# Gated chunk attention with an FFN gate: the output kept with tokens on the partitions, a one-pass transpose, one gate product, and an earlier LayerNorm apply

**Profile.** One profiled execution on the slowest core, in us unless ns is written; L12 is line 12 of the kernel. 1 busy time (PEld: TensorE's weight loads), 2 busy tenths in 40 slices (PEclk: granted clock), 3 DMA queues, 4 the chain that ended last, 5 costly groups with the idle time before them and its releaser, 6 DMA issues.

```text
span 1004.2 us, 17894 instructions
## 1 busy us (share of the span) xinstructions
PE 954.6 (95%) x5820; PEld 785.8 (78%) x5820; DVE 843.5 (84%) x1336; ACT 749.8 (75%) x3097; POOL 592.4 (59%) x511
## 2 busy tenths in 40 slices
PE   5899999999999999999999999999999999999995
PEld 5588787887878888787887878888787887878884
DVE  4389898888988889898888989888898888989896
ACT  4786877777786786877778786786877778787761
POOL 1274675756566574674756566474674756566482
PEclk9999999999999999999999999999999999999998
DMA  4132222223132132222123132132223213122121
GB/s 113 44 106 85 75 85 95 64 86 116 44 117 85 44 117 85 76 84 103 67 75 116 44 117 85 46 114 85 82 78 106 70 70 116 47 103 85 57 93 53
DMA packets 40988, 83.67 MB, mean 83 GB/s; under 512 B 3512, under 2 KB 32576, under 8 KB 32704
## 3 DMA queue, kind: packets, MB, share of 16 engines
q1 hardware_dynamic: 40896, 82.53, 23.5%
HBM read 77.80 MB, written 4.72 MB: 82 GB/s over the span
## 4 chain that ended last, share of the span: by engine, by line
PE 79%; ACT 10%; DVE 3%; POOL 2%; issue 2%; DMA 2%; SPq 1%; POOLq 0%; ACTq 0%; DVEq 0%
PE PJ L411 30%; PE OUT L453 11%; PE SC L556 11%; PE OUT L461 8%; PE SC L441 4%; ACT vp L701 4%; POOL att L1114 2%; ACT xn L618 2%; PE BK L433 2%; ACT wqk_in L687 2%; PE MI L400 1%; PE MI L404 1%; PE MI L382 1%; PE MI L396 1%; DVE total L988 1%
## 5 line engine op out<-in xcount | busy, mean ns | idle before, releaser
L687 ACT ACTIVATE wqk_in<-PJ 128x128 f32<-128x128 f32 x1024 | 271.8, 298 | 12.6 <-PE PJ L411 9.4
L687 ACT ACTIVATION_READ_ACCUMULATOR wqk_in<-PJ 128x1 f32 x1024 | 233.2, 231 | 0.0
L1114 POOL TENSOR_TENSOR att<-own,inv_total 64x512 f32<-64x512 f32 x64 | 94.9, 1483 | 169.8 <-DVE inv_total L990 169.8
L411 PE MATMUL PJ<-w_hi,xT_hi 128*128 128x512 f32 x384 | 183.6, 478 | 11.8 <-ACT wqk_in L687 11.6
L411 PE MATMUL PJ<-w_lo,xT_hi 128*128 128x512 f32 x384 | 151.8, 395 | 0.0
L411 PE MATMUL PJ<-w_hi,xT_lo 128*128 128x512 f32 x384 | 151.6, 395 | 0.0
L1081 POOL TENSOR_TENSOR wo_in<-p_q,q_decay 128x512 f32<-128x512 f32 x96 | 127.0, 1341 | 37.8 <-DVE p_q L939 37.8
L939 DVE TENSOR_TENSOR p_q<-p_raw,factors 128x512 f32<-128x512 f32 x128 | 116.3, 949 | 28.8 <-DMA factors<-factors_hbm 28.4
L1092 POOL TENSOR_TENSOR v_lo<-wv_in,v_hi 128x512 fp32r<-128x512 f32 x96 | 124.8, 1319 | 18.3 <-ACT v_hi L640 18.3
L556 PEld LDWEIGHTS SC<-xT,p_q 128*128 128x128 f32 x1024 | 124.1, 192 | 9.7 <-DVE p_q L939 3.4
L453 PEld LDWEIGHTS OUT<-attT,vp 128*128 128x128 f32 x1024 | 125.2, 193 | 6.4 <-issue 1.0
(11 more groups left out here) (146 smaller groups left out, 1931.5 us busy)
## 6 DMA issues: line engine op xcount, KB each, us to landing
factors<-factors_hbm SPq DMA_DIRECT2D x64, 1024.0 KB, 4.7
xs<-in_x SPq DMA_DIRECT2D x16, 256.0 KB, 5.1
y<-in_x SPq DMA_DIRECT2D x16, 256.0 KB, 2.9
out<-y SPq DMA_DIRECT2D x16, 256.0 KB, 2.3
factors_hbm<-factorsT SPq DMA_DIRECT2D x64, 8.0 KB, 1.3
wqk_in<-in_Wq SPq DMA_DIRECT2D x1, 512.0 KB, 4.5
wqk_in<-in_Wk SPq DMA_DIRECT2D x1, 512.0 KB, 5.8
wo_in<-in_Wo SPq DMA_DIRECT2D x1, 512.0 KB, 4.2
```

Source lines behind the costliest of these rows:

```text
L411: last = pe.matmul(pb[:, :], lhsT, rhs, start=(i == 0), stop=(i == len(hi_lo_pairs) - 1))
L687: last = act.activation(squared[:, k * HB + i, :], PJ[k % 2][:, i * D:(i + 1) * D], ACT.Square, accum_out=ssq[b][:, k * HB + i:k * HB + i ...
L1114: pool.tensor_tensor(att[b][CH:P, :, CH:P], own[b][CH:P, :, :], inv_total[b][CH:P, :].rearrange("p (h o) -> p h o", o=1) .broadcast_to([CH ...
```

**Starting point.**

| | before |
|---|---|
| time, median of 3 (us) | 1007.3 (1005.5 to 1007.84) |
| the profiled execution's own time (us) | 1006.0 |
| its span (us) | 1004.2 |
| granted TensorE clock, share of full | 0.997 |
| TensorE matmul busy (us) | 954.6 (95%) |
| VectorE busy (us) | 843.5 (84%) |
| ScalarE busy (us) | 749.8 (75%) |
| GpSimd busy (us) | 592.4 (59%) |
| TensorE in the chain that ended last | 79% of the span |

**Computes.**

```python
xn = layernorm(x)
q, k, v = (xn @ W.T per head for W in (Wq, Wk, Wv))      # 8 heads
g = sigmoid(xn @ Wg.T + bg)                              # one gate per token and head
q = rms_norm(q) * qk_gain;  k = rms_norm(k)
scores = where(tril, q_chunk @ k_chunk.T, -inf) / sqrt(128)
y_in = softmax(scores) @ v_chunk
gamma = exp(sum over the chunk of log(g))                # one per chunk and head
# over the chunks:  y_cross = q_n @ state;  state = state * gamma_n + k_n.T @ v_n
s = (y_in + y_cross) @ Wo.T
xr, xk = mu * xn + (1 - mu) * xn shifted by one token    # mu_r, mu_k
ffn = sigmoid(xr @ W_r.T) * (square(relu(xk @ W_k.T)) @ W_v.T)
out = x + s * silu(ffn)
```

**Change tried.** OUT gets tokens on the partitions: `attend` and `cross` swap their two operands, and so do the `r` and `v` products of the FFN, each done in four pieces of 128 tokens. `finish` and its semaphore are gone; VectorE multiplies OUT with the gate and adds the residual from SBUF. `factorsT_stage` uses a transpose instead of a product with the identity; in tile 0 it comes after the product of the first half of v (on TensorE) and its copy (on ScalarE). The three gate sums are one product of an all-ones matrix with a `log_g` that holds three kinds of rows, zero where a kind has none. In tile 0 `xn_stage` (the four LayerNorm passes of the next sequence) stands ahead of the exp instead of after the second copy of v, and `shift_stage` follows the statistics directly.

```diff
@@ TensorE
             def gate_stage(s):
                 pe.wait_ge(logg_ready, s + 1)
-                for kind in range(3):
-                    last = pe.matmul(MI[:, kind * NT * H:(kind + 1) * NT * H], span[:, kind, :],
-                                     log_g[:, :, :].rearrange("p j h -> p (j h)"), start=True, stop=True)
-                last.then_inc(gates_filled, 1)
+                pe.matmul(MI[:, 0:3 * NT * H], all_ones[:, :], log_g[:, :, :, :].rearrange("p k j h -> p (k j h)"),
+                          start=True, stop=True).then_inc(gates_filled, 1)

             def r_stage(s):
-                pe.matmul(MI[:, :], small_wT[:, 0:D], xr[:, :], start=True, stop=True).then_inc(r_filled, 1)
+                for j in range(NT):
+                    last = pe.matmul(MI[:, j * D:(j + 1) * D], xr[:, j * P:(j + 1) * P], small_wT[:, 0:D],
+                                     start=True, stop=True)
+                last.then_inc(r_filled, 1)
...
             def factorsT_stage(b, count):
                 pe.wait_ge(rms_ready, count)
-                pe.matmul(BK[1][0:NR, 0:P], rms[b][:, :], ident[:, :], start=True, stop=True)\
+                pe.transpose(BK[1][0:NR, 0:P], rms[b][:, :], ident[:, :])\
                     .then_inc(factorsT_filled, 1)
...
                 if j == 0:
-                    need(pe, y_ready, s)
+                    need(pe, sg_ready, s)
...
-                    last = pe.matmul(OUT[:, j * P:(j + 1) * P], vp[j % 2][:, h * D:(h + 1) * D],
-                                     attT[j % 2][:, h, :], start=(j == 0 and h == 0), stop=(h == H - 1))
+                    last = pe.matmul(OUT[:, j * D:(j + 1) * D], attT[j % 2][:, h, :],
+                                     vp[j % 2][:, h * D:(h + 1) * D], start=(j == 0 and h == 0), stop=(h == H - 1))
...
-                    last = pe.matmul(OUT[:, j * P:(j + 1) * P], state[:, h, :], p_dec[:, h, :],
+                    last = pe.matmul(OUT[:, j * D:(j + 1) * D], p_dec[:, h, :], state[:, h, :],
                                      start=(h == 0), stop=False)
...
-            def finish(s):
-                pe.wait_ge(sg_ready, s + 1)
-                for j in range(NT):
-                    last = pe.transpose(OUT[:, j * P:(j + 1) * P], sgT[:, j * P:(j + 1) * P], ident[:, :])
-                last.then_inc(outT_filled, 1)
...
                     if j == 0:
                         r_stage(s)
-                        if s > 0:
-                            finish(s - 1)
-                        factorsT_stage((j + 1) % 2, g + 2)
...
                             project(np_, nj, job(s, j, v_at(s, j) + half), (4 + half,))
+                        if j == 0 and half == 0:
+                            factorsT_stage((j + 1) % 2, g + 2)
                         if j < NT - 1:
                             increment(s, j, half)
@@ ScalarE
-                act.activation(decay[par][:, :, :, :].rearrange("p k j h -> p (k j h)"), MI[:, n:3 * n], ACT.Exp)\
-                    .then_inc(decay_ready, 1)
+                act.activation(decay[par][:, 0, :, :].rearrange("p j h -> p (j h)"), MI[:, n:2 * n], ACT.Exp)
+                act.activation(decay[par][0:CH, 1, :, :].rearrange("p j h -> p (j h)"), MI[0:CH, 2 * n:3 * n],
+                               ACT.Exp).then_inc(decay_ready, 1)
...
-                    if nxt:
+                    if nxt and j > 0:
                         factorsT_stage(nb, g + 2)
...
                     if j in V_BEFORE_EXP and nxt:
                         v_stage(nb, job(s, j, v_at(s, j)), 0, g)
+                    if j == 0:
+                        factorsT_stage(nb, g + 2)
+                        if not last_s:
+                            xn_stage(s + 1, 1 - par)
                     act.wait_ge(shifted_ready, g + 1)
                     act.activation(own[j % 2][:, :, :], own[j % 2][:, :, :], ACT.Exp, scale=SCALE)\
...
-                    if j == 0 and not last_s:
-                        xn_stage(s + 1, 1 - par)
@@ VectorE
             def gate_stage(s):
                 dve.wait_ge(zl1p_ready, s + 1)
-                dve.scalar_tensor_tensor(log_g[:, :, :], zb[:, :, :], 0.0, z_l1p[:, :, :], ALU.min, ALU.subtract)\
-                    .then_inc(logg_ready, 1)
+                for kind, rows in ((0, slice(0, CH)), (1, slice(0, P)), (2, slice(CH, P))):
+                    last = dve.scalar_tensor_tensor(log_g[rows, kind, :, :], zb[rows, :, :], 0.0, z_l1p[rows, :, :],
+                                                    ALU.min, ALU.subtract)
+                last.then_inc(logg_ready, 1)
...
                         if not last_s:
                             norm_stats(s + 1, 1 - par, x_loads(s, par))
+                            shift_stage(s + 1)
...
-                    if j == 0 and not last_s:
-                        shift_stage(s + 1)
...
                     if j == 0 and not first:
-                        dve.wait_ge(outT_filled, s)
+                        dve.wait_ge(sg_ready, s)
                         dve.wait_ge(residual_in, s * 16)
-                        dve.tensor_tensor(y_flat, OUT[:, :], y_flat, ALU.add)\
+                        dve.tensor_tensor(y_flat, sg[:, :], y_flat, ALU.add)\
                             .then_inc(y_ready, 1)
```

More of the change, by code:

```diff
@@ L79, in build @@
         ident16 = sb("ident16", [P, P], BF16)
-        span = sb("span", [P, 3, P])
+        all_ones = sb("all_ones", [P, P])
         woT = sb("woT", [P, H, D])
@@ L110, in build @@
         f_exp = sb("f_exp", [P, T])
-        gT = pair("gT", [P, T])
+        g_act = pair("g_act", [P, T])
         zb = sb("zb", [P, NT, H])
@@ L114, in build @@
         z_l1p = sb("z_l1p", [P, NT, H])
-        log_g = sb("log_g", [P, NT, H])
+        log_g = sb("log_g", [P, 3, NT, H])
         decay = pair("decay", [P, 2, NT, H])
         q_decay = pair("q_decay", [P, NT, H, 2])
-        sgT = sb("sgT", [P, T])
+        sg = sb("sg", [P, T])
         y = sb("y", [P, NT, D])
@@ L159, in build @@
         y_out = sem("y_out")
-        zeroed = sem("zeroed")
         consts_ready = sem("consts_ready")
@@ L199, in build @@
         fsig_done = sem("fsig_done")
-        gT_ready = sem("gT_ready")
+        g_ready = sem("g_ready")
         proj_filled = sem("proj_filled")
@@ L234, in build @@
         sg_ready = sem("sg_ready")
-        outT_filled = sem("outT_filled")
         y_ready = sem("y_ready")
@@ L403, in v_stage @@
                 pe.wait_ge(kact_ready, s + 1)
-                pe.matmul(MI[:, :], small_wT[:, 2 * D:3 * D], k_act[:, :], start=True, stop=True)\
-                    .then_inc(v_filled, 1)
+                for j in range(NT):
+                    last = pe.matmul(MI[:, j * D:(j + 1) * D], k_act[:, j * P:(j + 1) * P],
+                                     small_wT[:, 2 * D:3 * D], start=True, stop=True)
+                last.then_inc(v_filled, 1)
             def product(n, pb, hi_lo_pairs):
@@ L594, in _ @@
             attend(NSEQ - 1, 1, NT - 1)
-            finish(NSEQ - 1)
         @block.scalar
@@ L869, in silu_stage @@
                 dve.wait_ge(fsig_done, s * 2 + 2)
-                dve.tensor_tensor(gT[par][:, :], ffn[:, :], f_exp[:, :], ALU.mult).then_inc(gT_ready, 1)
+                dve.tensor_tensor(g_act[par][:, :], ffn[:, :], f_exp[:, :], ALU.mult).then_inc(g_ready, 1)
             def setup_stage(n):
@@ L901, in _ @@
             shift_stage(0)
-            dve.memset(span[:, :, :], 0.0).then_inc(zeroed, 1)
+            dve.memset(log_g[:, :, :, :], 0.0)
             for b in range(2):
                 dve.memset(q_decay[b][:, :, :, 0], 1.0)
[L906 to L909, removed]
+                dve.memset(decay[b][CH:P, 1, :, :], 1.0)
+            dve.memset(all_ones[:, :], 1.0).then_inc(consts_ready, 1)
             for b in range(2):
@@ L943, in run @@
                         dve.wait_ge(av_done, g)
-                        dve.wait_ge(gT_ready, s)
-                        dve.tensor_tensor(sgT[:, :], OUT[:, :], gT[1 - par][:, :], ALU.mult).then_inc(sg_ready, 1)
+                        dve.wait_ge(g_ready, s)
+                        dve.tensor_tensor(sg[:, :], OUT[:, :], g_act[1 - par][:, :], ALU.mult).then_inc(sg_ready, 1)
                     if j == 0:
@@ L1016, in _ @@
             dve.wait_ge(av_done, NSEQ * NT)
-            dve.wait_ge(gT_ready, NSEQ)
-            dve.tensor_tensor(sgT[:, :], OUT[:, :], gT[1][:, :], ALU.mult).then_inc(sg_ready, 1)
-            dve.wait_ge(outT_filled, NSEQ)
+            dve.wait_ge(g_ready, NSEQ)
+            dve.tensor_tensor(sg[:, :], OUT[:, :], g_act[1][:, :], ALU.mult).then_inc(sg_ready, 1)
+            dve.wait_ge(sg_ready, NSEQ)
             dve.wait_ge(residual_in, 16 * NSEQ)
-            dve.tensor_tensor(y_flat, OUT[:, :], y_flat, ALU.add).then_inc(y_ready, 1)
+            dve.tensor_tensor(y_flat, sg[:, :], y_flat, ALU.add).then_inc(y_ready, 1)
         @block.gpsimd
```

**Effect.** The kernel now needs 2.5% less time.

| | before | after |
|---|---|---|
| time, median of 4 runs (us) | 1007.57 | 982.42 (982.02 to 983.50) |
| ratio, with its 95% interval | 1 | 0.9747 (0.9731 to 0.9764) |
| span of the profiled execution (us) | 1004.2 | 981.7 |
| TensorE matmul busy (us) | 954.6 | 921.4 |
| VectorE busy (us) | 843.5 | 866.2 |

What follows compares the result with a forecast made beforehand. TensorE, busy for 95% of the span, was taken to bound the kernel. 0.85 us a sequence times 16 is 13.6 us, plus about 1.3 us at the end: together 15 us, giving 992.5 us, range 982 to 1003.

Steps and rivals of the forecast that it cites:

- the turn of the rms factors: Four turns per sequence on TensorE go from two passes to one: 0.12 us off each, 0.5 in all.
- the earlier shift: VectorE's shift, moved ahead in tile 0; the prediction gave no term for it.
- Gate sums: On TensorE, three gate sums become one product: 0.59 us to about 0.2, a gain of 0.4 us per sequence.
- Closing transposes and tile 0: Per sequence, four closing transposes leave TensorE, 0.44 us; tile 0 gains only about 0.25 us, its exp ending later.
- TensorE's wait for the squares: In tile 0, the 0.7 us wait goes, 11.6 us over the kernel, replaced mostly by the wait for GpSimd.
- the passes: In tile 0, ScalarE runs the LayerNorm passes, 1.64 us, ahead of the exp, which ends later.
- Tile 1: Its gain is one of the three turns outside tile 0, counted at 0.36 us together, 0.12 us each.
- Pieces of the r and v products: The r and v products keep their columns in four pieces: 0.05 us more each.
- The swapped operands of attend and cross: Attend and cross on TensorE only swap their two operands: no change in time.
- The end: The kernel's end loses one transpose step with its waits, about 1.3 us.
- The way to the other side: Later exp makes tile 0's transposes 1.0 us late: 16 us lost against 11 gained, 1011 us; slower by over 0.2%: 0.08.

**Why the prediction was right in its direction and too small in its size.**

A sequence is worked through in four tiles of 128 tokens; the time of a tile is here the median distance on TensorE from its third projection product to that of the next tile. The forecast of 992.5 us came with a range of 982 to 1003, and 982.4 us lies at its very edge. That it lies in it at all is luck: two errors of about 10 us each went against each other, the turn of the rms factors priced too low and the earlier shift priced at nothing. With the shift and the LayerNorm passes left late the same kernel took 972.9 us, outside the range.

**The main cause of the 25 us is the turn of the rms factors (`factorsT_stage`).** With that one line changed in the kernel before (a transpose instead of a product with the identity) the time was 985.5 us against 1008.8: 23 us. All the rest of the change, with the shift and the passes left late, takes another 13 us off, and moving those two ahead puts about 11 back. The changed kernel with the product put back took 994.2 us against 982.4. That is only half of the 23, because in two of the four tiles TensorE then waits less for other engines: tiles 2 and 3 of a sequence grew by 0.42 and 0.41 us, tiles 0 and 1 by nothing, and the waits for GpSimd and for the copy of vp shrank by 7.2 and 6.2 us over the kernel.

**The step that failed is the price of the turn.** The forecast took 0.12 us off each turn, one pass of 0.11 us out of two. The runs show 0.40. In the kernel before the product took 0.32 us for itself, and the three passes behind it took 0.88 us in the chain where three such passes elsewhere take 0.69. Both numbers could be read before: 0.32 is not two passes of 0.11, and the missing 0.10, and the longer neighbour, are time that a turn costs beyond its passes. With the same product widened to 128 stationary columns only 0.09 to 0.11 us a turn came back in tiles 2 and 3 (988.3 us in all). So the larger part was the cost of a 16-column product among 128-column ones, which the transpose, also with 16 columns, does not have. Why the product has it is not shown. In tiles 2 and 3 alone this is 0.56 us a sequence beyond the forecast, 9 us.

**Gate sums.** Three products became one. Forecast was a gain of 0.4 us a sequence; in the chain they went from 0.59 to 0.19, and tile 2 differs by 0.43 between the kernel with the transpose alone and the one with the whole change but a late LayerNorm. Right. No run had it alone. (The forecast's terms, 0.25 in tile 0, 0.36 for three turns and 0.4 here, less 0.1, add up to 0.91 us a sequence; it went on with 0.85.)

**Closing transposes and tile 0.** The forecast gave tile 0 a gain of only 0.25 us because the exp would be late. It was 0.42, so the sum there was close, but what it rested on was not. The forecast had the earlier LayerNorm end TensorE's wait for the squares (ScalarE's sums for the rms factors), have most of it replaced by a wait for GpSimd, and leave a little gain. The wait did go, from 11.6 to 1.1 us, but in tile 0 no wait for GpSimd came: TensorE waits there for ScalarE's copy of vp, which stands behind the late exp, and that wait grew by 12.7 us over the kernel:

```profile
461.75 0.50 PE L412 MATMUL PJ<-w_hi,xT_hi 128*128 128x512 f32 x1 [0.80 <-ACT vp L695]
```

The waits for GpSimd grew by 7.7 us, nearly all of it in tile 1. With shift and passes put back in their old places, and all else of the change kept, the kernel took 972.9 us, by the ratios 11 us less: that is what the two moves cost. Without them tile 0 shrank by 0.81 us against the kernel before. Between that kernel and the one with the transpose alone, 0.52 us of tile 0 go with the rest of the change. The four closing transposes of 0.44 us are the likeliest part of it; no run took them out alone.

**Shift.** The forecast had priced the passes (1.64 us ahead of the exp) and put the shift, VectorE's step that needs rstd from ScalarE, at nothing. With the shift alone in its early place the kernel took 981.7 us, nearly all of the loss. VectorE waits 0.68 us there for ScalarE's rstd, its subtraction then falls on an addition of GpSimd and takes 1.11 us instead of 0.69, and the exp waits for it. The passes cost little beside that: 0.21 us gained in tile 0, 0.43 lost in tile 1.

**Tile 1.** The forecast counted a gain of 0.12 us there; the tile took 0.06 us more. VectorE reaches it late, is busy for 14.9 of the 15.3 us from the first tile's row sum to the end of the second's reciprocal, and slows again beside GpSimd (1.34 us for the subtraction); TensorE's wait for GpSimd there grew from 0.45 to 0.90 us. With shift and passes late the tile took 0.43 us less. Here the parts of the change collide: the late VectorE and the quicker turn, behind which TensorE releases GpSimd's product for the state, bring that product ahead of the subtraction. With the turn as a product again the subtraction came first and took 0.69 us; with the 128-column product GpSimd was 0.13 us ahead, the subtraction took 1.46 us and the tile 0.12 more.

**Pieces of the r and v products.** The forecast charged 0.05 us each; the r product took 0.89 us in eight passes against 0.86 in two. A small cost, rightly small. The swapped operands of attend and cross cost nothing in the chain: 1.78 us for sixteen passes before and after.

**The end.** The forecast counted 1.3 us for the last closing transposes with their waits. In the profiled executions of the two kernels it does not show: from the start of the last transposes of the attention to the store it took 6.90 us before and 7.10 after, since those transposes and the products behind them ran 0.9 us longer at the lower granted clock. In the changed kernel with shift and passes late, where they took about as long as before, that stretch was 6.13 us: the term is there, with 0.8 us. The kernel after lost more ahead of it: from the attention products of the last sequence's third tile to those of its fourth it took 13.81 us against 11.73, with a granted clock of 0.55 from 960.00 to 963.40 us, after TensorE had waited 2.69 us for GpSimd.

The way to the other side that the forecast named, tile 0 a whole microsecond late, did in part happen: tiles 0 and 1 lost 0.82 us to the two moves against the same kernel with shift and passes late. The turn's gain was simply larger.

**What to carry to other kernels.**

Price an instruction by what the chain gives it and its neighbours, not by its count of passes: a small product with few stationary columns among full ones cost 0.5 us here with the gap behind it, and the same result by a transpose 0.11. Before an operation is moved ahead on an in-order engine, look for the wait that it carries along: a step of 0.16 us that was moved up brought a wait of 0.68 us with it, and cost 9 us in all. Ask what a quicker engine releases earlier, and what that then runs beside. A wait that vanishes from the list is worth only what the next wait in the same tile leaves of it.

**What the runs showed of the hardware that was not expected.**

A product with 16 stationary columns was dearer than one with 128: 0.32 us for two passes and 0.2 lost behind it, against 0.22 and no loss.

VectorE's subtraction of two SBUF tensors took 0.69 us with no GpSimd instruction beside it (tile 3) and up to 1.54 us beside one. The one that started second paid: in tile 0 of the kernel after GpSimd's addition started 0.49 us ahead of the subtraction and took 1.04 us beside VectorE's 1.10; in the kernel before it started 0.09 us behind the subtraction and took 1.50 beside VectorE's 0.69:

```profile
469.69 0.69 DVE L979 TENSOR_TENSOR own<-own,top 128x512 f32<-128x512 f32 x1
...
469.78 1.50 POOL L1097 TENSOR_TENSOR r_sig<-r_exp,ones 128x512 f32<-128x512 f32 x1 [2.32 <-ACT r_exp L666]
```

The subtraction of tile 0 took 1.10 us after and 0.69 before in each of the first fifteen sequences.

The granted clock fell at the end of both kernels, after TensorE had stood idle for 4.72 us for GpSimd. In the kernel after it was at its lower level, 1.2 GHz, through the whole of the stretch in which the last products start, in the kernel before through most of it. From the windows (stretch: length, busy time and instructions by engine, granted clock, DMA share, GB/s), the kernel before first:

```profile
994.60:998.00 3.40, 3.32 (x17) 2.96 (x18) 0.41 (x1) 1.19 (x2) 0.00 (x0) 0.60 0.00 0
```

```profile
971.90:975.30 3.40, 3.39 (x15) 3.10 (x16) 0.41 (x1) 1.19 (x2) 0.00 (x0) 0.50 0.00 0
```

The same sixteen products of the last attention, with operands swapped, took 3.29 us before and 3.75 after.
